# The last layer's sums as one row: a TensorE turn and a single-partition store in a recommendation MLP

## The diff under test

Before, each batch tile's sum over 512 columns stands in two columns of `y`, one float on each partition, and two DMAs of 128 x 4 bytes store the sigmoids. After, TensorE multiplies each of the four columns of `y` (128x1) as stationary operand with the identity (128x128), which leaves it as a row of 128 floats on one partition of a PSUM bank that layer 1 has left; the two parts are added there. Two of these multiplies stand between the two parts of the last batch tile, one behind them, and the last one waits for VectorE's last sum. ScalarE takes one sigmoid of the 1x256 row, with the last bias as its bias, and one DMA stores 1 KB from one partition. VectorE's two additions of the last bias are gone.

```diff
--- before.py
+++ after.py
@@ -160,8 +160,7 @@
     squeezed_parts = sb("squeezed_parts", [STACK, NB], f32r)
     se2_parts = sb("se2_parts", [STACK, NATURAL * P], f32r)
     y = sb("y", [P, BTILES, PARTS])
-    y_bias = sb("y_bias", [P, BTILES])
-    y_out = sb("y_out", [P, BTILES])
+    y_row = sb("y_row", [1, NB])
     warm = sb("warm", [1, 2])
     bank = ctx.enter_context(nc.psum_tensor("bank", [P, 8, BANK], f32))
 
@@ -180,6 +179,9 @@
 
         return h1_bank(0, 0) if bt and part else bank[:, SMALL + HALVES + bt, :]
 
+
+
+    y_bank = h1_bank(0, 1)
 
     def h2_row(bt):
         return wraw[:, bt, 0:HID2]
@@ -202,7 +204,7 @@
     tile_done = sem("tile_done")
     w2_hi, w2_lo = sem("w2_hi"), sem("w2_lo")
     h1_psum, h1_ready, h1_turned, h1_hi, h1_lo = (sem(n) for n in ("h1_psum", "h1_ready", "h1_turned", "h1_hi", "h1_lo"))
-    h2_psum, h2_biased, y_sum, y_biased, y_ready = (sem(n) for n in ("h2_psum", "h2_biased", "y_sum", "y_biased", "y_ready"))
+    h2_psum, h2_biased, y_sum, y_turned, y_ready = (sem(n) for n in ("h2_psum", "h2_biased", "y_sum", "y_turned", "y_ready"))
     out_done = sem("out_done")
 
 
@@ -355,10 +357,9 @@
                     if W2_ROTATION <= at < W2_ROTATION + KT2:
                         k = at - W2_ROTATION
                         sp.dma_start(w2raw[:, k, :], w2[:, k, :]).then_inc(w2_in, 16)
-            for bt in range(BTILES):
-                sp.wait_ge(y_ready, bt + 1)
-                sp.dma_start(out[bt], y_out[:, bt:bt + 1]).then_inc(out_done, 16)
-            sp.wait_ge(out_done, 16 * BTILES)
+            sp.wait_ge(y_ready, 1)
+            sp.dma_start(out.rearrange("b p o -> o (b p)"), y_row[:]).then_inc(out_done, 16)
+            sp.wait_ge(out_done, 16)
 
         @block.gpsimd
         def _(pool):
@@ -439,10 +440,9 @@
                 for half in range(HALVES):
                     act.wait_ge(h1_turned, HALVES * bt + half + 1)
                     nc.scalar.activation(h1hi[:, bt, half, :], turned_bank(half), ACT.Relu).then_inc(h1_hi, 1)
-            for bt in range(BTILES):
-                act.wait_ge(y_biased, bt + 1)
-                act.wait_ge(y_sum, PARTS * (bt + 1))
-                nc.scalar.activation(y_out[:, bt:bt + 1], y[:, bt, 1:2], ACT.Sigmoid, bias=y_bias[:, bt:bt + 1]).then_inc(y_ready, 1)
+            act.wait_ge(tail_in, 64)
+            act.wait_ge(y_turned, 1)
+            nc.scalar.activation(y_row[:], y_bank[0:1, 0:NB], ACT.Sigmoid, bias=b3s[0:1, :]).then_inc(y_ready, 1)
 
         @block.vector
         def _(dve):
@@ -590,9 +590,6 @@
                     dve.wait_ge(h2_biased, at + 1)
                     nc.vector.scalar_tensor_tensor(row, row, 0.0, w3s[:, cols], ALU.max, ALU.mult,
                                                    accum_out=y[:, bt, part:part + 1]).then_inc(y_sum, 1)
-                    if part == 0:
-                        dve.wait_ge(y_sum, at + 1)
-                        nc.vector.tensor_tensor(y_bias[:, bt:bt + 1], y[:, bt, 0:1], b3s[:], ALU.add).then_inc(y_biased, 1)
 
         @block.tensor
         def _(pe):
@@ -687,6 +684,11 @@
                     nc.tensor.matmul(dst, hi, w2lo[:, k, cols], start=False, stop=False)
                     last = nc.tensor.matmul(dst, lo, w2hi[:, k, cols], start=False, stop=k == KT2 - 1)
                 return last
+
+            def turn_sum(bt, part):
+                pe.wait_ge(y_sum, PARTS * bt + part + 1)
+                return nc.tensor.matmul(y_bank[0:1, bt * P:(bt + 1) * P], y[:, bt, part:part + 1], ident[:],
+                                        start=part == 0, stop=part == PARTS - 1)
 
             def project(blk):
                 pe.wait_ge(v_ready[blk], 1)
@@ -731,6 +733,9 @@
                 for half in range(HALVES):
                     last = layer2(1, half, part, cols)
                 last.then_inc(h2_psum, 1)
+                for earlier in range(PARTS if part == 0 else 1):
+                    turn_sum(part, earlier)
+            turn_sum(1, PARTS - 1).then_inc(y_turned, 1)
 
     return nc
```

## The program it belongs to

```python
x = (emb - bn_mean) * rsqrt(bn_var + BN_EPS) * bn_weight + bn_bias
V0 = x.reshape(2048, 40, 8)                       # 40 fields of 8
A = relu(relu(V0.mean(-1) @ se_w1.T) @ se_w2.T)   # a gate for each field
Vse = V0 * A[:, :, None]
p = concat([bilinear_all(Vse, w_bl), bilinear_all(V0, w_bl)], axis=1)   # (t[:, i] * V[:, j] of all pairs, t = V @ w_bl.T)
h = relu(p.reshape(2048, 12480) @ d_w1.T + d_b1)  # to 1024
h = relu(h @ d_w2.T + d_b2)                       # to 512
out = sigmoid(h @ d_w3.T + d_b3)                  # to 1
```

## Baseline

| what | value |
|---|---|
| time, median of 3 runs | 316.93 us (316.44 to 317.05) |
| profiled execution, span of the slowest core (core 3) | 338.8 us, mean granted clock 0.877 |
| the same, core 5 | 313.4 us, mean granted clock 0.973 |
| the same, all cores | 306.8 to 338.8 us |
| TensorE, VectorE, ScalarE busy (core 3) | 93%, 61%, 44% of the span |
| ScalarE, copy of 128x256 (L387) | 401 ns each |
| ScalarE, sigmoid of 128x1 (L445) | 295 ns each |

### One profiled run, no edit

How to read it: one execution, slowest core, us unless ns; L and a number is a source line. 1 busy time by engine, 2 the same in 40 slices (tenths; PEclk the granted TensorE clock), 3 DMA queues, 4 the chain that set the end, 5 groups by cost and what they waited for, 6 DMA issues and landing times.

```text
span 338.8 us, 5161 instructions; the slowest of 8 cores (306.8 to 338.8 us)
## 1 busy us (share of the span) xinstructions
PE 315.7 (93%) x1285; PEld 256.3 (76%) x1285; DVE 207.0 (61%) x351; ACT 148.1 (44%) x224; POOL 52.0 (15%) x102
## 2 busy tenths in 40 slices
PE   5987959999999999999999999999999999999960
PEld 2565838888888888888887888888888888888850
DVE  4648359655655655665665565577789966662430
ACT  1746434344344344344344434444576655540200
POOL 2112102111111111111111111111111221000000
PEclk9797978888888888888888888899999999999995
DMA  6599839998998996754858684766965655300000
GB/s 164 150 286 277 301 97 294 311 248 251 287 280 268 301 292 220 266 169 172 266 177 266 219 269 144 235 199 200 263 201 188 209 198 189 126 0 0 2 1 0
DMA packets 31438, 67.62 MB, mean 200 GB/s; under 512 B 5293, under 2 KB 17202, under 8 KB 31410
## 3 DMA queue, kind: packets, MB, share of 16 engines
q0 software_dynamic: 14112, 51.39, 47.1%
q1 hardware_dynamic: 17298, 15.90, 18.6%
HBM read 55.34 MB, written 0.00 MB: 163 GB/s over the span
## 4 chain that ended last, share of the span: by engine, by line
PE 82%; DMA 7%; SPq 5%; issue 1%; DVE 1%; ACT 0%; DVEq 0%; ACTq 0%
PE bank L655 26%; PE bank L658 26%; PE bank L652 26%; DMA t_twice<-t_tab 3%; SPq L293 3%; DMA v_tab<-x_rows 2%; DMA within<-v_tab 2%; SPq L303 2%; PE bank L686 1%; PE bank L688 1%; PE bank L687 1%; SPq L271 1%; PE bank L677 1%; PE bank L641 0%; PE bank L639 0%
## 5 line engine op out<-in xcount | busy, mean ns | idle before, releaser
L474 DVE TENSOR_TENSOR wlo<-wraw,whi 128x1024 fp32r<-128x1024 f32 x98 | 119.9, 1224 | 85.4 <-ACT whi L379 85.4
L379 ACT ACTIVATE whi<-wraw 128x1024 fp32r<-128x1024 f32 x98 | 103.9, 1060 | 141.2 <-PE bank L658 129.0
L655 PE MATMUL bank<-wlo,phi 128*128 128x512 f32 x380 | 126.8, 417 | 7.6 <-DVE wlo L474 7.6
L652 PE MATMUL bank<-whi,phi 128*128 128x512 f32 x380 | 126.7, 417 | 0.0
L658 PE MATMUL bank<-whi,plo 128*128 128x512 f32 x380 | 126.4, 416 | 0.0
L655 PEld LDWEIGHTS bank<-wlo,phi 128*128 128x128 f32 x380 | 78.4, 207 | 24.8 <-issue 8.8
L652 PEld LDWEIGHTS bank<-whi,phi 128*128 128x128 f32 x380 | 78.0, 206 | 16.9 <-issue 0.8
L658 PEld LDWEIGHTS bank<-whi,plo 128*128 128x128 f32 x380 | 78.3, 206 | 16.4
L370 POOL DMA_DIRECT2D wraw<-w x98 | 51.8, 529 | 237.9 <-DVE wlo L474 236.6
L387 ACT ACTIVATE phi<-praw 128x256 fp32r<-128x256 f32 x97 | 38.9, 401 | 12.7 <-DVE praw L470 12.7
L482 DVE TENSOR_TENSOR plo<-praw,phi 128x256 fp32r<-128x256 f32 x97 | 40.5, 418 | 0.0
(11 more groups left out here) (67 smaller groups left out, 67.3 us busy)
## 6 DMA issues: line engine op xcount, KB each, us to landing
wraw<-w POOLq DMA_DIRECT2D x98, 512.0 KB, 5.5
left<-t_twice SPq DMA_DIRECT2D x26, 128.0 KB, 5.0
w2raw<-w SPq DMA_DIRECT2D x8, 256.0 KB, 6.9
left<-t_twice SPq DMA_DIRECT2D x26, 64.0 KB, 5.0
t_twice<-t_tab SPq DMA_DIRECT2D x8, 128.0 KB, 6.5
within<-t_tab SPq DMA_DIRECT2D x10, 56.0 KB
within<-v_tab SPq DMA_DIRECT2D x10, 56.0 KB
b1s<-b SPq DMA_DIRECT2D x1, 512.0 KB, 6.1
```

The costliest lines, as they stand in the source:

```text
L379: nc.scalar.activation(whi[:, n % W_RING, :], wraw[:, n % W_RAW, :], ACT.Copy).then_inc(w_hi, 1)
L474: nc.vector.tensor_tensor(wlo[:, n % W_RING, :], wraw[:, n % W_RAW, :], whi[:, n % W_RING, :].bitcast(f32), ALU.subtract).then_inc(w_lo, 1)
L652: nc.tensor.matmul(h1_bank(bt, h), whole, w[0][h], start=False, stop=False)
L655: nc.tensor.matmul(h1_bank(bt, h), whole, w[1][h], start=False, stop=False)
```

## Measured

Run time went down by 2.4%.

The changed kernel's time is 0.976 of that before (95% interval 0.9727 to 0.9796): from a median of 317.05 us to 309.55 us, 7.5 us less. These medians are of the fast executions alone, five of six before and two of six after, as in the slow ones some cores get a lower clock. In the profiled executions the granted clock differs from core to core, so spans are compared only where the clock was nearly full. Otherwise the wait between the store's issue and the end of the kernel is read; after the change it is 1.41 to 1.53 us on all cores, at mean clocks of 0.88 to 1.00.

The account below looks back on a forecast made before the run. The prediction took the kernel's end to be a chain after the last matmul, closed by the wait for the store's landing. Saving 7.0 us less 1.1 us added gives 5.9 us less: 311.0 us, 8 in 10 between 308.5 and 313.8.

Parts of the forecast that it names:

- The landing of the new store: At the kernel's end: the 1 KB store lands in 2.5 us instead of 10.8 (core 5), saving 7.0 us.
- What was added to the chain: From TensorE's last products to the store's issue: turns, load, handover and wider sigmoid together add 1.1 us.
- The two turns between the two parts of the last batch tile: In TensorE's stream ahead of the last part: 0.27 us each, pushing the last product back by 0.55 us.
- turn and handover: Behind VectorE's last sum: the last identity multiply costs 0.27 us, its load and the extra handover about 0.2 us.
- the wider sigmoid: On ScalarE before the store: the sigmoid over 256 columns costs 0.1 us more than the 0.29 us of one column.
- The third turn: On TensorE behind the last product: the third identity multiply lies under VectorE's work, off the path.
- the loss of VectorE's additions: On VectorE: the additions taken away were off the path, so no saving was counted.
- the reason given: At the final stores: many tiny writes cause the wait, some 9 us, and the second store queues behind the first.
- The way to the other side: At the final store: landing costs about 9 us whatever its size, only the added 1.1 us remain: 318.0 us; slower 0.05.

## Review

### Why the prediction was right, and where its sizes and one reason were off

**What made the kernel faster.** The end of the kernel was a wait for stores made of single floats that lie side by side in memory. From the last store's issue to the end it took 6.8 to 14.3 us by core (median about 10); with one contiguous piece of 1 KB it takes 1.41 to 1.53 us. With everything else of the change kept and only the 1 KB cut into 256 pieces of 4 bytes, the landing went back to 6.6 us in the median, and cut into 16 pieces of 64 bytes it was 1.7 us on every core. The turn by TensorE, VectorE's lost additions and the row on one partition gain nothing themselves: they make the contiguous piece possible and cost 1.4 us. 8.6 - 1.4 = 7.2 us, measured 7.5 (6.5 to 8.7).

**The landing of the new store: right in kind, too small in size.** The prediction took 2.5 us for it, from the first load of the kernel, and put the gain at 7.0 us, between the shortest and a long wait among the cores. The store landed 1.2 us behind its issue, the kernel ended 1.46 us behind it, and the gain was 8.6 us in the median. The forecast of 311.0 us was 1.45 us too long: this term accounts for 1.6 us the one way and the longer chain for 0.3 the other. The time stayed inside the range of 308.5 to 313.8. How near the 7.0 us was is in part luck: it was chosen between two cores, 6.5 and 10.8 us, and the landings of the last store before ran from 6.5 to 14.0 us.

The Trainium skill, page "DMA: Bandwidth & Descriptors", section "Anatomy of one DMA — SWDGE (gpsimd) path", puts the fixed cost of a DMA at about 2.0 us and most of it in the target memory's confirmation, without which the semaphore can't be updated. The traces agree on where it sits: with the row stored as 256 single floats, core 5's packets moved in two slices of 0.43 us, through 2.2 us behind the issue, and the landing came at 11.9 us. The page's figure is for DMAs issued by GpSimd; the store here is issued by SyncE, and its 1.46 us to the end of the kernel is less; for this store the measurement decides.

**What was added to the chain: 1.1 us forecast, 1.4 measured.** The two turns between the two parts of the last batch tile were put at 0.55 us and cost 0.70: from the last product of one part to that of the other it is 3.58 us in place of 2.88. That the forecast was near is luck. It took the 0.27 us that one transpose lasts as what a turn costs TensorE's stream; but eight transposes in a row take 1.03 us in the changed kernel, and a turn is two records, so that the two turns took 0.53 to 0.60 us, and 0.1 us or more went to the changes from products to turns and back. Behind the last product the prediction had 0.47 us for turn and handover and 0.1 for the wider sigmoid; together they measured 0.70. The sigmoid rose from 0.29 to 0.47 us, nearly twice the rise that was read off a 128x256 copy at 0.40. The third turn lay under VectorE's work, and the loss of VectorE's additions shortened nothing, both as forecast.

**Why the old stores were slow: the reason given was half wrong.** The prediction took the wait to come from the many tiny writes, and the second store to queue behind the first. Tiny and many does not tell it by itself. 128 floats stored alone and 256 floats stored from one partition both landed in 6.6 us in the median. 256 floats written 512 bytes apart, in a scratch tensor, landed in 2.6 us, and 128 pairs into the output's 1 KB in 3.8 us. The reading that fits all of these is that the wait grows with how many pieces share the same stretch of memory: 16 to every 64 bytes, 6.6 us; 8, 3.8 us; 1, 1.7 us. That it is the neighbours and not the small size of a piece rests on the one run with the floats apart, which also wrote to another tensor and ran on another chip than the 256 floats side by side. The runs don't show how long such a stretch is.

Nor is it the second DMA that queues: with both batch tiles in a single DMA of two columns the landing was still 7.0 to 13.6 us, median 10.0, against 9.8 for the second of the two stores before. With the first store left out, the last one landed in 6.6. What adds the 3 us when both columns are stored, and not when the same 256 floats come from one partition (6.6 us), stays open: these two differ in the number of partitions that are read, and may differ in which pieces each engine takes and in the order in which neighbours are written; none of this was run by itself. Open too is why single cores were far off: core 5 of one chip took 11.9 us with the 256 floats from one partition and 12.2 us with the 128 floats alone, where the other cores had 6.3 to 7.8, but 1.7 us like all others with pieces of 64 bytes.

**The way to the other side did not come.** It held that the landing is a fixed cost of any store, whatever its size. 1.46 us for the 1 KB against about 10 for two times 512 bytes rules that out.

### What to carry to other kernels

A kernel that ends with one float on each of 128 partitions should be read behind its last compute instruction: here 10 of 317 us passed there, with no engine busy and the packets long moved. Make such a result contiguous before it is stored, even by a turn through TensorE that costs 1.4 us; pieces of 64 bytes were nearly as good as one of 1 KB (1.7 us to landing), pieces of 8 bytes were not (3.8 us). Price a final store from stores of like shape, not from loads, and price the turn as chain: place the early part of it where TensorE would otherwise wait. Here the third turn, which lay in TensorE's wait for VectorE, added nothing, while the two ahead of the last part added 0.70 us; TensorE still sat idle for 0.91 us before the last turn, so an estimate from these rows is that those two (0.53 to 0.60 us) would have fitted in as well. That order was not run.

### What was not expected of the hardware

- 256 writes of 4 bytes land in 2.6 us when they lie 512 bytes apart in a scratch tensor, and in 6.6 us when they lie side by side in the output: small neighbours, not small pieces, were slow in these two runs (on two chips), and the wait came after the last packet was through (2.1 to 2.3 us behind the issue in both).
- The landing of small neighbouring writes scatters widely between cores (6.5 to 14.0 us for the second stores before), while a contiguous 1 KB ends within 1.41 to 1.53 us of its issue on all cores, whether their mean granted clock was 0.88 or 1.00.
- A store from one partition of 1 KB in one piece used two packets, and 16 pieces of the same bytes used 32; the 16 pieces were about half a microsecond slower to the end (2.0 against 1.46 us).
